# Lag between activation front and gate/up matmuls cut from five tiles to one, weight loads issued first

### Which function is being tuned?

```python
x = x + attn(layernorm(x), ...)
x = x + ffn(layernorm(x), w_gate, w_up, w_down)

def _act_quant(x):
    scale = 127.0 / clip(max(abs(x), axis=-1, keepdims=True), 1e-05)
    return clip(round(x * scale), -128, 127) / scale
def _weight_quant(w):
    scale = 1.0 / clip(mean(abs(w)), 1e-05)
    return clip(round(w * scale), -1, 1) / scale
def _bitlinear(x, w):
    return einsum('bsi,oi->bso', _act_quant(x), _weight_quant(w))
def ffn(x, w_gate, w_up, w_down):
    gate = silu(_bitlinear(x, w_gate))
    up = _bitlinear(x, w_up)
    return _bitlinear(gate * up, w_down)
```

### What does the change do?

The weight loads are emitted at the head of the stage. The loop runs with a lag of one tile: `main_mm(t - 1)` carries the front of tile t, and `stage1_pe(t)` now stands inside `main_mm`, behind its matmuls and ahead of the final maximum, instead of behind the whole of it. The buffers tq16, aq2T and smal shrink to two slots. `front_a(0)` no longer waits for the fence.

```diff
-    tq16 = sb(st_ffnA, "tq16", [128, 6 * D], F16)
+    tq16 = sb(st_ffnA, "tq16", [128, 2 * D], F16)
-    aq2T = sb(st_ffnA, "aq2T", [128, 5 * D], BF16)
+    aq2T = sb(st_ffnA, "aq2T", [128, 2 * D], BF16)
-    smal = sb(st_ffnA, "smal", [128, 96], F32)
+    smal = sb(st_ffnA, "smal", [128, 32], F32)
...
-    def emit_wgwu_loads():
-        for c in range(CH):
-            wgld[c] = ...
-        for c in range(CH):
-            wuld[c] = ...
+    for c in range(CH):
+        wgld[c] = (("dWL", "dWL1")[c % 2], dma(
+            "sync", ("dWL", "dWL1")[c % 2], lambda e, c=c: e.dma_start(
+                wgT[:, c * DI:(c + 1) * DI],
+                s_q["g"].ap()[:, c * 128:(c + 1) * 128],
+                transpose=True), waits=wg_done + fA))
+    for c in range(CH):
+        wuld[c] = ...
...
-            waits=[("cAC", st1v[t]["vR2"])] + (fA if t == 0 else [])
-            + dbg_w(), drain=True)
+            waits=[("cAC", st1v[t]["vR2"])] + dbg_w(), drain=True)
...
+        if nxt is not None:
+            stage1_pe(nxt)
         vHM_final = dv(lambda e, sm=sm, s=s: e.reduce_max(
...
-    PLAG = min(5, TQ)
     for t in range(TQ):
         emit_ctx(t)
-        if t < PLAG:
-            emit_ln2fin(t)
-            stage1_front_a(t)
-            stage1_front_b(t)
+        if t >= 1:
+            main_mm(t - 1, nxt=t)
         else:
-            main_mm(t - PLAG, nxt=t)
+            emit_ln2fin(0)
+            stage1_front_a(0)
+            stage1_front_b(0)
+            stage1_pe(0)
         emit_eqt_load(t + 2)
         emit_ctx_xload(t + 2)
-        stage1_pe(t)
-        if t == PLAG - 1:
-            emit_wgwu_loads()
-    for t in range(TQ - PLAG, TQ):
-        main_mm(t)
+    main_mm(TQ - 1)
```

More of the change, by code:

```diff
@@ L822, in build_nc @@
     wgld, wuld = {}, {}
-    def emit_wgwu_loads():
-        for c in range(CH):
[L826 to L830, removed]
-        for c in range(CH):
[L832 to L836, removed]
+    for c in range(CH):
[5 more added lines that the diff above has]
+    for c in range(CH):
+        wuld[c] = (("dWL", "dWL1")[c % 2], dma(
+            "sync", ("dWL", "dWL1")[c % 2], lambda e, c=c: e.dma_start(
+                wuT[:, c * DI:(c + 1) * DI],
+                s_q["u"].ap()[:, c * 128:(c + 1) * 128],
+                transpose=True), waits=wu_done + fA))
     GB = [pbA[:, 0:512], pbA[:, 512:D]]
@@ L936, in stage1_front_a @@
         s = t % 2
-        sm = 16 * (t % 6)
+        sm = 16 * s
         X2 = xt_buf[:, s * D:(s + 1) * D]
@@ L959, in stage1_front_b @@
     def stage1_front_b(t):
-        s = t % 6
+        s = t % 2
         sm = st1v[t]["sm"]
@@ L990, in stage1_pe @@
         nonlocal_tr = st1v[t]
-        s = t % 5
+        s = t % 2
         vTA = None
@@ L1008, in main_mm @@
         nonlocal vHQ_last
-        s2 = t % 2
-        s6 = t % 5
-        s = t % 6
+        s = t % 2
         sm = st1v[t]["sm"]
@@ L1031, in main_mm @@
             for c in range(CH):
-                vG = pe(lambda e, c=c, oc=oc, gp=gp, s=s6: e.matmul(
+                vG = pe(lambda e, c=c, oc=oc, gp=gp, s=s: e.matmul(
                     gp[:, 0:512], aq2T[:, s * D + c * 128:s * D + (c + 1) * 128],
@@ L1040, in main_mm @@
             for c in range(CH):
-                vU = pe(lambda e, c=c, oc=oc, up_=up_, s=s6: e.matmul(
+                vU = pe(lambda e, c=c, oc=oc, up_=up_, s=s: e.matmul(
                     up_[:, 0:512], aq2T[:, s * D + c * 128:s * D + (c + 1) * 128],
@@ L1060, in main_mm @@
                 + (dbg_w() if oc == 0 else []), drain=True)
-            dv(lambda e, oc=oc, s=s2: e.reduce_max(
+            dv(lambda e, oc=oc, s=s: e.reduce_max(
                 hmx[:, s * 8 + oc:s * 8 + oc + 1],
@@ L1066, in main_mm @@
             silu_free[ss] = [("cDV", vH)]
-        vHM_final = dv(lambda e, sm=sm, s=s2: e.reduce_max(
+        if nxt is not None:
+            stage1_pe(nxt)
+        vHM_final = dv(lambda e, sm=sm, s=s: e.reduce_max(
             smal[:, sm + 7:sm + 8], hmx[:, s * 8:(s + 1) * 8], axis=AX),
```

### What does the profiler show before the change?

The page is one execution under the profiler, slowest core; times in us unless marked ns, Lnnn a source line. Parts: engine busy times, 40 slices in busy tenths (PEclk is TensorE's granted clock), DMA queues, the critical chain, the costliest instruction groups (busy, mean ns, idle before and its releaser), DMA issues.

```text
span 2179.6 us, 17650 instructions; the slowest of 8 cores (2159.8 to 2179.6 us)
## 1 busy us (share of the span) xinstructions
PE 1316.7 (60%) x5801; PEld 559.3 (26%) x5801; DVE 707.1 (32%) x1339; ACT 672.7 (31%) x633; POOL 203.4 (9%) x44
## 2 busy tenths in 40 slices
PE   0062577776765444445611168878787878229999
PEld 0021122322232111111200023333333333004444
DVE  0020233433333444444353035545454333001111
ACT  0000023334415666550022045554655343100000
POOL 0100000000005555551000000000000000000000
PEclk9996877877777666667755588989899898559999
DMA  8724036654525666761126922121221101666664
GB/s 103 96 43 69 20 117 213 219 184 184 197 92 182 241 245 245 252 233 68 39 65 126 191 68 75 44 87 44 65 66 30 39 20 39 116 106 139 150 152 129
DMA packets 309194, 261.32 MB, mean 120 GB/s; under 512 B 262704, under 2 KB 262832, under 8 KB 305840
## 3 DMA queue, kind: packets, MB, share of 16 engines
q10 hardware_dynamic: 144384, 132.13, 21.6%
q1 hardware_dynamic: 160224, 117.56, 17.8%
q0 software_dynamic: 4496, 10.50, 3.8%
HBM read 159.50 MB, written 69.21 MB: 105 GB/s over the span
## 4 chain that ended last, share of the span: by engine, by line
PE 43%; DVE 12%; ACT 12%; DMA 11%; ACTq 8%; DVEq 5%; issue 4%; SPq 4%; POOL 0%; POOLq 0%
PE pbA L1032 9%; PE pbV L1041 8%; ACTq L68 7%; PE pbA L557 5%; DVEq L68 5%; PE pbV L1191 5%; PE pbA L1191 5%; PE pbV L557 3%; DMA wdT<-s_dq 3%; DMA wfqT<-s_wfq 3%; PE pbA L252 3%; ACT tq L1083 3%; ACT hqb L1087 2%; SPq L827 2%; ACT pwq L510 2%
## 5 line engine op out<-in xcount | busy, mean ns | idle before, releaser
L1032 PE MATMUL pbA<-wgT,aq2T 128*128 128x512 bf16 x1024 | 270.4, 410 | 149.8 <-ACT silu_b L1047 109.9
L1041 PE MATMUL pbV<-wuT,aq2T 128*128 128x512 bf16 x1024 | 253.9, 391 | 36.7 <-DMA wuT<-s_uq 36.7
L523 POOL TENSOR_TENSOR pwq<-ppb,pwq 128x4096 bf16<-128x4096 bf16 x24 | 189.8, 7930 | 541.1 <-ACT pwq L510 541.1
L1055 DVE SCALAR_TENSOR_TENSOR hmid<-pbV,smal,silu_b 128x512 f32<-128x512 f32 x128 | 96.1, 751 | 369.7 <-ACT silu_b L1047 191.3
L557 PE MATMUL pbA<-wckT,xrT 128*128 128x512 bf16 x512 | 182.6, 520 | 30.6 <-DVE xrT L622 30.6
L1032 PEld LDWEIGHTS pbA<-wgT,aq2T 128*128 128x128 bf16 x1024 | 103.7, 103 | 289.7 <-issue 188.4
L1191 PE MATMUL pbA<-wdT,hqT 128*128 128x512 bf16 x512 | 125.0, 396 | 79.9 <-DMA wdT<-s_dq 79.9
L1041 PEld LDWEIGHTS pbV<-wuT,aq2T 128*128 128x128 bf16 x1024 | 103.4, 101 | 171.4 <-issue 60.0
L1047 ACT ACTIVATE silu_b<-pbA,smal 128x512 f32<-128x512 f32 x128 | 88.0, 687 | 190.1 <-DVE hmx L1061 94.9
L557 PE MATMUL pbV<-wvT,xrT 128*128 128x512 bf16 x512 | 121.6, 380 | 0.0
L1191 PE MATMUL pbV<-wdT,hqT 128*128 128x512 bf16 x512 | 111.8, 379 | 0.0
(11 more groups left out here) (132 smaller groups left out, 1239.9 us busy)
## 6 DMA issues: line engine op xcount, KB each, us to landing
pchunk<-wg ACTq DMA_DIRECT2D x16, 2048.0 KB, 11.3
pchunk<-wu ACTq DMA_DIRECT2D x16, 2048.0 KB, 11.2
pchunk<-wd ACTq DMA_DIRECT2D x16, 2048.0 KB, 10.9
xt_buf<-x_own SPq DMA_DIRECT2D x32, 512.0 KB, 4.6
s_hq<-hqb SPq DMA_DIRECT2D x16, 1024.0 KB, 6.6
xt_buf<-x_oth SPq DMA_DIRECT2D x16, 512.0 KB, 8.8
s_gq<-pwq SPq DMA_DIRECT2D x8, 1024.0 KB, 9.8
s_uq<-pwq SPq DMA_DIRECT2D x8, 1024.0 KB, 11.6
```

The costliest lines, as they stand in the source:

```text
L523: vW = p.op("gpsimd", lambda e, SGP=SGP, PWQ=PWQ: e.tensor_tensor(PWQ, SGP, PWQ, op=ALU.add), [("cAC", prep2_ac[k])], "cGP", 1)
L1032: vG = pe(lambda e, c=c, oc=oc, gp=gp, s=s6: e.matmul(gp[:, 0:512], aq2T[:, s * D + c * 128:s * D + (c + 1) * 128], wgT[:, c * DI + 512 * ...
L1041: vU = pe(lambda e, c=c, oc=oc, up_=up_, s=s6: e.matmul(up_[:, 0:512], aq2T[:, s * D + c * 128:s * D + (c + 1) * 128], wuT[:, c * DI + 512 ...
L1055: e.scalar_tensor_tensor(hmid[:, oc * 512:(oc + 1) * 512], up_[:, 0:512], smal[:, sm + 6:sm + 7], silu_b[:, ss * 512:(ss + 1) * 512], op0= ...
```

### How fast was the old version?

| what | before |
|---|---|
| time, median of 2 runs | 2179.51 us (2178.92 to 2180.1) |
| the profiled execution's own time | 2182.46 us |
| its span, slowest core (3) | 2179.6 us |
| spans of the 8 cores | 2159.8 to 2179.6 us |
| PE busy | 1316.7 us (60%) |
| DVE busy | 707.1 us (32%) |
| ACT busy | 672.7 us (31%) |
| gate matmuls (L1032), idle before them until the SiLU (L1047) | 109.9 us |
| up matmuls (L1041), idle before them until the load of wuT | 36.7 us |

### Faster or slower?

The kernel now needs 2.6% less time.

| what | before | after |
|---|---|---|
| time, median | 2180.28 us (8 runs) | 2122.42 us (10 runs) |
| ratio, 95% interval | | 0.9738 (0.9717 to 0.9759) |
| the profiled execution's own time | 2182.46 us | 2120.59 us |
| its span, slowest core | 2179.6 us (core 3) | 2119.0 us (core 1) |
| first context product to the first tile's final maximum | 192.9 us | 118.6 us |

The last three lines are medians over the eight cores of one profiled execution, worked out from the first and last starts of two lines. Some executions of some kernels fell into a slower state of the chip; the ratios here, and the gains and medians of the experiments, are of the fast ones alone. The final maximum is the small VectorE reduction at the end of each tile's gate and up work, L1067 before and L1064 after. The kernel became 57.9 us faster: 74.3 us were gained in front of the loop and 17.4 us paid in it.

What follows compares the result with a forecast made beforehand. After the sweep the kernel was taken as bound first by latency, then by transfers, its main loop by the VectorE-ScalarE chain. Terms -72.5 + 10 + 11 = -51.5 us gave 2128 us, range 2114 to 2143.

Steps and rivals of the forecast that it cites:

- the weight loading started about 73 us earlier: Between sweep and first up matmuls: loads right behind the fence, loading of the same length, first tile's up matmuls 72.5 us earlier.
- Four more contexts in the loop: Main loop: 14 instead of 10 of the 15 steps carry a context, at 2.5 us each, costing 10 us.
- The copy on the chain: Main loop: copy of transposed activations now precedes the final maximum that ScalarE's quantization awaits, 15 x about 0.74 = 11 us.
- Should cost nothing: Main loop: TensorE's first gate product also waits for the copy, inside an existing wait for ScalarE, costing 0 us.
- The way to a slower kernel: Main loop: transposes, copy, first product expose 5 us a step, returning 75 us, about 2192 us; within 2% 0.19, slower 0.02.

### Why was the prediction right?

**The main cause: the weight loading started about 73 us earlier, because the five fronts no longer stood ahead of it.** A front is a tile's context, second layernorm and quantization, about 15 us. Predicted were 72.5 us; from the first context product to the first tile's final maximum (the small VectorE reduction at the end of a tile's gate and up work) the eight cores' median fell from 192.9 to 118.6 us, 74.3 us. The loading itself stayed at 91 us, with the DMA engines full in both kernels. The runs show that the fronts ahead of the loads, and small transfers queued behind them, set this, and not the lag as such. With the lag of one alone, the loads still behind one front, the kernel gained 60.9 us. With the lag of five kept and the loads started at the fence between the fronts' transfers, it gained 52.2 us. With the lag of five and all loads first it gained only 21.3 us, since three fronts then waited for x tiles queued behind the loads on the same sync queue. Only both parts of the change together got the whole 74 us.

**Four more contexts in the loop.** The loop is the time from the first to the last of the 16 final maxima, 15 steps from tile to tile. The prediction said 4 x 2.5 = 10 us, from one step with a context and one without. This term was right: from a final maximum to TensorE's restart behind the next SiLU a step takes 13.80 us with a context and 11.34 us without, 2.46 us more, and summed over the loop this piece grew by 9.9 us. That two single steps gave it was partly luck. Whole steps vary by up to 1.6 us with the time that TensorE goes on at half rate behind the restart, and the two that were read happen to have the same (23.8 us from restart to last product); the averages of whole steps differ by only 38.62 - 36.54 = 2.1 us on that core. The contexts cost as much in the kernel with the lag of one alone, 10.3 us. It doesn't show in its loop, 569.2 us against 568.5 us, because the products behind TensorE's restart took 9.8 us less there: 56 of 120 restarts (15 steps, eight cores) were at TensorE's full rate, in the kernel before none.

**The copy on the chain.** The prediction said 15 x 0.74 = 11 us for VectorE's copy of the transposed activations ahead of the final maximum. Putting the copy there in the kernel before, lag unchanged, lengthened ten steps from 38.62 to 39.25 us; in the changed kernel the stretch from the last up product to the final maximum grew from 1.85 to 2.45 us, 8.4 us over the loop. So the path was right and the size a third too large: 0.60 us and not 0.74, and 14 steps and not 15, as the first tile's copy lies ahead of the loop. Contexts and copy together, 9.9 + 8.4 us, less 1.1 us by which the products became shorter, make 17.2 of the 17.4 us measured in the loop (568.5 to 585.9 us); 21 were predicted.

**"Should cost nothing".** The prediction held that TensorE's wait for the copy in front of a tile's first gate product lies inside its wait for ScalarE. The trace agrees: the first wait is 1.7 us and the second shrinks from 7.8 to 6.6 us. The way to a slower kernel, 5 us exposed on every step, didn't happen for the same reason.

**The sum.** -74.3 + 17.4 is -56.9 us, against -57.9 us measured and -51.5 us predicted. Of the 6.4 us between the last two, 3.6 us are the loop's terms, 1.8 us the front's, and 1.0 us lies outside both.

**What the prediction didn't see.** The changed kernel isn't the best of this family: with its copy put back behind the final maximum it took 0.9662 of the time before and not 0.9738, about 16 us less. The loop became 15.0 us shorter (585.9 to 570.9 us). Of this 8.4 us are the copy and 7.0 us lie between TensorE's restart behind the SiLU and a tile's last up product (344.3 to 337.3 us over the loop). There 39 of 120 restarts were at full rate and in the changed kernel none; slow matmuls stood ahead of TensorE's wait for ScalarE instead, where they cost nothing.

**What stays open.** Why the slow matmuls move wasn't settled. With a wait that starts the first product 1.15 us later and the copy left early, the loop lost only 2.2 us, most of it in the last step. But TensorE's wait for the SiLU was still 4.6 us on average there, against 3.5 us with the copy late, and only 10 of 120 restarts were at full rate, 8 of them in the last step. So that run doesn't exclude that it takes both a later start and a shorter wait.

### What carries over to other kernels?

When a stage ends in a big load, look at what the load waits for in program order and not only at its length: here 91 us of transfers needed nothing of the 73 us of work in front of them, and starting them first gave 74 us. Moving the load ahead isn't enough if small transfers that the overlapped work needs share its in-order queue; either need few of them, as a lag of one does, or weave them in and pay for each wait between. And a 0.7 us copy is hidden or costs 0.6 us on every step, by one place in the program order of its engine. To find what a step is made of, cut it where one engine hands over to the next: whole steps varied by up to 1.6 us here, the piece with the context on it hardly at all.

### What did the runs show of the hardware?

- The 16 transposing loads, 16.8 MB by the size of the two tiles, took 91 us, 184 GB/s, with a DMA share of 1.0. The Trainium skill, DMA: Bandwidth & Descriptors, section "Latency and other measured facts", gives an effective 261 GB/s for a DMA transpose whose middle dimension isn't contiguous. By that figure an estimate for the loads would be 64 us; the measurement decides. These ran on all eight cores at once, and no run here was on one core.
- In the kernel before and the changed one TensorE ran matmuls at half rate behind its wait for the SiLU in every step of the loop, on every core, after 4.0 to 8.2 us without work: 8 matmuls took up to 3.57 us in place of 1.73 us, and the granted clock of the loop was 0.89 before (core 3) and 0.91 after (core 1). With the copy late it was 0.93 on core 1 and 0.94 on core 5, and 39 of 120 steps went on at full rate, after waits of 0.4 to 3.4 us; others were at half rate after waits of 2.6 to 5.0 us. The Trainium skill, TensorE: Matmul & The Clock Gate, section "Part 1: The HAM clock gate (the "warmup" mystery)", states two rates, 1.2 and 2.4 GHz, with the lower as the idle state; the trace agrees, with 3.57 us against 1.73 us.
- Unexpected: with the copy late TensorE was busy longer and the loop shorter. On core 1 its busy time in the loop went from 462.9 us (copy early, loop 586.4 us) to 467.3 us (copy late, loop 569.9 us), so its idle time fell from 123.5 to 102.6 us. How much time slow matmuls cost depends on which side of a wait they fall.
